# Product-key attention: gathered tiles redistributed between the dense steps and the attentions

## The diff under test

Before, an event began every eighth dense slot: 27 of the 32 in the first batch from slot 28 on, 31 in the second from slot 4 on; the remaining 5 and 1 were handled in the attention, one in every 12 slots from slot 8 on. After, the places are still eight slots apart (28 of them in the first batch, 31 in the second), but four places of each batch are left free: the 6th, 12th, 18th and 24th of the first, the 10th, 16th, 22nd and 28th of the second. That leaves 24 and 27 events in the dense slots, and 8 and 5 in the attentions, one in every eight slots from slot 1 on. As an event's transpose now falls on other slots of a head, TensorE's wait on y_kept ahead of it counts the halves of the projection that were begun by then.

```diff
-EVENT_START = (28, 4)
-EVENT_EVERY = 8
-EVENTS_A = (27, 31)
 EVENTS = 32
-EVENT_B_START, EVENT_B_EVERY = 8, NP
+EVENT_LAGS = 10
+GAPS = ((5, 11, 17, 23), (9, 15, 21, 27))
+
+
+def event_slots(b):
+
+    first = (28, 4)[b]
+    return [at for j, at in enumerate(range(first, SLOTS_B - EVENT_LAGS, 8)) if j not in GAPS[b]]
+
+
+EVENT_SLOTS = [event_slots(b) for b in range(B)]
+EVENTS_A = [len(at) for at in EVENT_SLOTS]
+EVENT_B_START, EVENT_B_EVERY = 1, 8
 
 
 def due(n, lag):
 
-    b = n // SLOTS_B
-    at = n % SLOTS_B - EVENT_START[b] - lag
-    if at < 0 or at % EVENT_EVERY or at // EVENT_EVERY >= EVENTS_A[b]:
-        return None
-    return b * EVENTS + at // EVENT_EVERY
+    b, at = n // SLOTS_B, n % SLOTS_B - lag
+    return b * EVENTS + EVENT_SLOTS[b].index(at) if at in EVENT_SLOTS[b] else None
...
                         if due_b(b, slot, 9) is not None:
-                            pe.wait_ge(y_kept, 2 * e)
+                            pe.wait_ge(y_kept, 2 * e - (k < 3) + (k >= 8))
                             turn_gathered(due_b(b, slot, 9))
```

## The program it belongs to

```python
def _L1_ffn_ref(x, Wq_pk, pk_keys, Wq, keys_table, values_table, Wo):
    ...
    q = (x @ Wq).reshape(b, n, HEADS, DIM) * DIM ** (-0.5)
    kv_scores, indices = _pk(x, Wq_pk, pk_keys)
    offsets = jnp.arange(HEADS, dtype=indices.dtype) * NUM_KV
    ind = indices + offsets[None, None, :, None]
    k = jnp.einsum('bnhk,bnhkd->bnhd', kv_scores, keys_table[ind])
    v = jnp.einsum('bnhk,bnhkd->bnhd', kv_scores, values_table[ind])
    sim = jnp.einsum('bihd,bjhd->bhij', q, k)
    ...
    attn = jax.nn.softmax(sim, axis=-1)
    out = jnp.einsum('bhij,bjhd->bhid', attn, v)
    ...
    return out @ Wo
```

## Where the time went without the edit

| | |
|---|---|
| time, median of 3 runs | 4561.88 us (4561.78 to 4562.86) |
| the profiled execution's own time | 4563.27 us |
| its span | 4561.5 us |
| PE busy | 3538.7 us (78%) |
| DVE busy | 3253.7 us (71%) |
| ACT busy | 1868.2 us (41%) |
| POOL busy | 1885.8 us (41%) |
| POOL L2505, gathers, x1024 | 1090.5 us, mean 1065 ns; idle before them 620.0 us |
| ACT L2780, scaling of gathered rows, x1024 | 325.7 us, mean 393 ns; idle before them 175.4 us |
| PE L2590, first matmul of a dense slot, x1024 | 563.7 us, from 1127.8 us to 2783.7 us |

### Its profile

One profiled execution on the slowest core, in us unless ns is written; L12 is line 12 of the kernel. 1 busy time (PEld: TensorE's weight loads), 2 busy tenths in 40 slices (PEclk: granted clock), 3 DMA queues, 4 the chain that ended last, 5 costly groups with the idle time before them and its releaser, 6 DMA issues. The chain is left out here.

```text
span 4561.5 us, 49587 instructions
## 1 busy us (share of the span) xinstructions
PE 3538.7 (78%) x13764; PEld 2091.5 (46%) x13871; DVE 3253.7 (71%) x7629; ACT 1868.2 (41%) x4058; POOL 1885.8 (41%) x1391
## 2 busy tenths in 40 slices
PE   4555777765899888899988888996538888888676
PEld 2223332333344434454443433554427776666664
DVE  5986788875999888234988842228988888888255
ACT  3765655631345444333554442321014444443311
POOL 0000688851477777242777773000013333333200
PEclk7775888875999999999999998995855555555555
DMA  0003000001122222110222220000000000000000
GB/s 23 0 1 75 1 1 1 1 6 45 53 71 73 70 74 70 26 32 23 72 72 75 71 77 26 0 1 25 0 14 0 0 0 0 0 0 0 4 7 10
DMA packets 68808, 125.68 MB, mean 28 GB/s; under 512 B 31156, under 2 KB 32886, under 8 KB 66936
## 3 DMA queue, kind: packets, MB, share of 16 engines
q0 software_dynamic: 32768, 67.17, 5.8%
q1 hardware_dynamic: 35832, 56.18, 4.3%
HBM read 122.75 MB, written 0.52 MB: 27 GB/s over the span
## 5 line engine op out<-in xcount | busy, mean ns | idle before, releaser
L2505 POOL DMA_INDIRECT pkm_got<-in_pk_rows,pkm_rows x1024 | 1090.5, 1065 | 620.0 <-issue 310.0
L2039 POOL TENSOR_TENSOR gat_e<-gat_e,gat_cnt 128x2048 f32<-128x2048 f32 x64 | 351.5, 5492 | 1151.8 <-DVE gat_e L2063 1151.8
L2590 PE MATMUL pkm_ps_l<-pkm_simT,pkm_pick 128*128 128x512 f32 x1024 | 563.7, 633 | 56.7 <-ACT pkm_e_now L2799 55.5
L2566 PE MATMUL pkm_ps_kv<-pkm_w_now,pkm_table 128*128 128x512 f32 x1024 | 535.5, 605 | 5.7 <-DVE pkm_w_now L3129 1.2
L1986 PE MATMUL gat_ps_a<-graph_feat,gat_turned 128*128 128x5 f32 x2048 | 431.0, 339 | 133.3 <-ACT gat_turned L2023 133.3
L2799 ACT ACTIVATE pkm_e_now<-pkm_ps_l 128x512 f32<-128x512 f32 x512 | 304.2, 594 | 528.7 <-PE pkm_ps_l L2590 483.8
L1986 PEld LDWEIGHTS gat_ps_a<-graph_feat,gat_turned 128*128 128x128 f32 x2048 | 431.5, 315 | 161.2 <-ACT gat_turned L2023 160.4
L3129 DVE SCALAR_TENSOR_TENSOR pkm_w_now<-pkm_ps_m,pkm_e_now 128x512 f32<-128x512 f32 x512 | 349.6, 683 | 216.8 <-ACT pkm_e_now L2799 135.2
L1084 PE MATMUL treeo_ps<-tree_w,treeo_x_now 128*128 128x512 bf16 x1504 | 368.6, 406 | 130.3 <-DVE treeo_handed L1147 116.6
L2780 ACT ACTIVATE pkm_got<-pkm_got,pkm_weight 128x128 f32<-128x128 f32 x1024 | 325.7, 393 | 175.4 <-DMA pkm_got<-in_pk_rows,pkm_rows 175.1
L1104 ACT ACTIVATE treeo_by_act<-treeo_ps,tree_gates 128x64 f32<-128x64 f32 x1280 | 279.6, 332 | 207.5 <-PE treeo_ps L1084 176.8
(11 more groups left out here) (658 smaller groups left out, 6701.7 us busy)
## 6 DMA issues: line engine op xcount, KB each, us to landing
pkm_table<-in_pk_table SPq DMA_DIRECT2D x128, 256.0 KB, 2.8
pkm_got<-in_pk_rows,pkm_rows POOLq DMA_INDIRECT x1024
gate_raw<-in_tree_w SPq DMA_DIRECT2D x16, 512.0 KB, 8.6
pkm_pick<-in_pk_pick SPq DMA_DIRECT2D x1, 2048.0 KB
conv_ids<-in_ids SPq DMA_DIRECT2D x2, 512.0 KB, 6.5
emb_pos<-in_positions SPq DMA_DIRECT2D x1, 1024.0 KB
keys_src<-in_edges SPq DMA_DIRECT2D x1, 1024.0 KB
keys_dst<-in_edges SPq DMA_DIRECT2D x1, 1024.0 KB
```

Of the source, the lines that this page charges most:

```text
L2039: g.tensor_tensor(e1[:, hd, :], e2[:, hd % 2, :], cnt[:, r, :], ALU.mult).then_inc(weighted, 1)
L2505: g.indirect_dma_start(got[:, q % GOT_RING, k, :], None, d["pk_rows"], bass.IndirectOffsetOnAxis(ap=rows[:, r, i, k:k + 1].bitcast(U32), a ...
L2566: pe.matmul(ps_kv[:, seg % 2, :], table[:, n // PIECE % RING, n % PIECE, :], w_now[:, n % 2, :], start=(c == 0), stop=(c == CHUNKS - 1)).t ...
L2590: pe.matmul(ps_l[:, n % 2, :], pick[:, c, :], simT[:, u % 2, hh, :], start=True, stop=True).then_inc(l_made, 1)
```

## Forecast, written ahead of the run

The prediction took GpSimd's gathers to pace the dense stretches after the first unit, with TensorE and VectorE close behind. It summed 4562 - 88 (dense steps) + 8 (attentions) = 4482 us, range 4435 to 4530.

## Measured

Faster: a run takes 2.5% less time than it did.

The changed kernel takes 4447.52 us (median of 4 runs, 4442.72 to 4450.56) against 4562.15 us before: ratio 0.9748, 95% interval 0.9731 to 0.9764, or 114.6 us less.

A forecast was written before the change was run, and what follows sets the result against it.

The forecast's parts named there:

- GpSimd paces the dense steps: Dense stretches after the first unit: GpSimd's unbroken gathers set the pace, some 22 us for a tile of sixteen.
- Seven tiles fewer, at 22 us each, take 154 us off GpSimd's pace: Dense steps: three tiles leave the first batch's, four the second's, 154 us less of GpSimd's pace.
- The next limit lies close, TensorE or VectorE: Dense stretches: at most 44, 49 and 21 us, 114 in all, can go before TensorE is full.
- 88 us gained in the dense steps: Dense steps: about three quarters of the 114 us counted as gained, 33 + 37 + 18 = 88 us.
- The first unit gains nothing: First unit: VectorE's lookups are the limit there, so no gain.
- 8 us given back in the attentions, for transposes and their waits: Attentions: the seven tiles moved in cost 8 us, allowed for transposes and their waits.
- a tile costs an attention little: Attentions: the one with five tiles is no longer than the stretch with one, so each tile costs little.
- The other side, gathers late in the attentions, 4612 us: Attentions: 13 tiles each hold ScalarE's queue about 10 us, dense steps give back only 80: 4612 us; slower 0.05.

## Review

### Why the prediction was right, and which term was too small

The main cause of the measured 114.6 us is the gather rate of GpSimd. Before, ScalarE waited 175.1 us in all for gathered rows, 35 times; after, 1.5 us. With fewer gathers in the old kernel, ten instead of sixteen to a tile (six rows left out) and no tile moved, it went from 4562.3 to 4454.3 us, 108 us of gain without the change. Moving the same seven tiles but leaving the free places in one block at the end of the dense steps gave only 25 us, with 144.0 us of waiting left. So it is the spread, which lets GpSimd catch up, that pays; the seven tiles fewer are not enough by themselves.

- *GpSimd paces the dense steps.* Right. The reading was that it issued gathers without a break, about 22 us to a tile, and that one late tile holds ScalarE's in-order queue and so everything behind it. The trace has the chain in one place: a 6.10 us wait of ScalarE for rows, then 3.49 us of TensorE idle for the exponential. The profile showed GpSimd only 41% busy over the span and 75% in the last unit (119.01 of 159 us); the 0.30 us of issue between two gathers fills nearly all the rest. The Trainium skill's "Perfetto Trace Analysis" ("Identifying the Most-Contended Engine") calls occupancy a fair measure of closeness to the limit for GpSimd. For gathers issued one by one the measurement decides otherwise: an engine at 75% set the pace. In the last unit of the changed kernel, where GpSimd no longer holds anything up, its share is the same (91.35 of 120 us, 76%), but it waits for a free buffer three times (0.9 us), where it waited for none before.
- *Seven tiles fewer, at 22 us each, take 154 us off GpSimd's pace.* Incomplete. The step counts tiles and says nothing of where the free places stand. With the same tiles moved and the free places at the end, 25 us were gained in place of 115: the number of tiles alone does not give the gain that this step stands for.
- *The next limit lies close, TensorE or VectorE.* Right: TensorE is busy 120.00 of 120.00 us in the last unit of the changed kernel. In the dense steps before it TensorE (346.57 of 358 and 455.31 of 471 us) and VectorE (341.00 and 442.14) are both nearly full.
- *88 us gained in the dense steps.* Too small; 123 were. The estimate took TensorE's idle time there as the most that could go, and about three quarters of it as gained, a share for which it gave no working. The idle time did shrink by 88 us (146.3 to 58.5 over both stretches): that this is the very number predicted is in part luck, as the share was a guess. But the busy time, taken as fixed, shrank by 35 (1221.7 to 1186.5). Behind a wait the granted clock had fallen to the lower of its two levels, 1.2 instead of 2.4 GHz: just after 3.49 us of idle it was 0.50 and a matmul took 2.08 us, before the wait 1.00 and 1.02 us. Without the waits the granted clock of these stretches rose from between 0.91 and 0.97 to 0.99 and above. The Trainium skill's "TensorE: Matmul & The Clock Gate" ("Part 1: The HAM clock gate") says that the clock is passed at half or full rate by how busy the engine has been lately; the trace agrees, with 0.50 behind the idle time and 1.00 ahead of it. The last unit shows the step best: 18 us were predicted for 150 of its 159 us, and it went from 159 to 120 us, 39, of which 22 were idle and 17 busy time. That the fall in busy time comes from the waits is borne out by the old kernel with ten gathers: the same matmuls at the same places were busy 44 us less. In the trace of the old kernel 73 records of one matmul are missing, and in that of the changed one none, so 35 us may be a little low; the old kernel with ten gathers misses as many as the old kernel, so the 44 us do not suffer from it.
- *The first unit gains nothing.* Right: at 1425 us both kernels had begun the same 105 dense slots.
- *8 us given back in the attentions, for transposes and their waits.* Right in size, but by luck: the 8 us outside the dense steps lie mostly elsewhere. Between the end of the first dense stretch and its attention the kernel spends 40 us after the change and 32 before, with TensorE busy 28.7 us in place of 22.0 for nearly the same records (60 and 58) at a granted clock of 0.57 in place of 0.73: most of it is the slower clock level, not transposes. The first attention kept its 255 us with eight tiles in place of five (GpSimd busy 125.87 us in place of 75.48); the second went from 252 to 257 us with five in place of one, and what stands ahead of it from 36 to 32 us, at a clock of 0.73 in place of 0.62. That a tile costs an attention little was read from 263 us with five tiles against 285 with one, stretches that do not begin at the same point; from the end of the dense steps on they took 290 and 289 us, so the conclusion stands.
- *The other side, gathers late in the attentions, 4612 us.* It did not happen; ScalarE's waits for rows came to 1.5 us over the whole span, the attentions included.

The sum of 4482 us thus missed 35 us, nearly all in the one term of TensorE's busy time; 4447.5 lay within the range of 4435 to 4530. What the tiles' own work in the dense slots costs is small: with ten gathers to a tile in both kernels, the new places are 9.7 us faster than the old ones.

### What to carry to other kernels

When a producer is a little slower than its consumers' schedule, a ring of buffers need not prevent the stall: here one of three did not. Free places spread through the schedule, with the displaced work put where the producer idles, removed it, and the same free places in one block at the end did not. Judge a producer by whether it waits for a free buffer in the stretch in question, not by its busy share: GpSimd's was 75% in the last unit while it set the pace and 76% when it no longer did. When waits are to be removed from TensorE's path, count the slower clock behind each wait as well: its busy time is no floor if the granted clock of the stretch is below 1.

### What the runs showed of the hardware that was not expected

Removing short waits (0.4 to 9.8 us each on ScalarE, 5.0 on average) gave back TensorE busy time too: 35 us beside 88 us of idle time with the change, 44 beside 77 with ten gathers to a tile, some 40 to 57% on top. And an indirect gather of 128 rows of 512 bytes cost GpSimd 1.06 us and 0.30 us of issue, nearly the same with ten gathers to a tile (1065 ns each) as with sixteen (1065 ns): the cost is for each gather, so that fewer gathers shorten a tile in proportion.
